# Who empties the PSUM banks of the normalised blocks and of the rows of maxima in an attention and FFN kernel

**Trace summary.** One profiled execution on the slowest core, in us unless ns is written; L12 is line 12 of the kernel. 1 busy time (PEld: TensorE's weight loads), 2 busy tenths in 40 slices (PEclk: granted clock), 3 DMA queues, 4 the chain that ended last, 5 costly groups with the idle time before them and its releaser, 6 DMA issues.

```text
span 637.4 us, 11247 instructions
## 1 busy us (share of the span) xinstructions
PE 606.4 (95%) x4253; PEld 366.0 (57%) x4257; DVE 480.3 (75%) x900; ACT 398.3 (62%) x817; POOL 103.1 (16%) x155
## 2 busy tenths in 40 slices
PE   2899999999999999999999999999998789999996
PEld 2797444446445445445444454463556678988886
DVE  5787999799999999999999999872437446333333
ACT  3363674576878788888888888788775223232331
POOL 3212553301012102021101020113132000000000
PEclk9899999699999999999999999999989899999999
DMA  6979233000231000321000040000000000000000
GB/s 215 331 250 281 67 95 108 0 2 2 56 96 52 1 1 4 89 74 41 2 1 2 1 123 29 2 3 2 1 2 1 1 1 32 2 1 33 2 33 34
DMA packets 24781, 33.02 MB, mean 52 GB/s; under 512 B 3940, under 2 KB 14216, under 8 KB 24712
## 3 DMA queue, kind: packets, MB, share of 16 engines
q1 hardware_dynamic: 24656, 32.29, 16.1%
q10 hardware_dynamic: 72, 0.02, 0.0%
HBM read 21.32 MB, written 10.49 MB: 50 GB/s over the span
## 4 chain that ended last, share of the span: by engine, by line
PE 84%; DVE 8%; ACT 4%; issue 2%; DMA 1%; POOL 0%; DVEq 0%; ACTq 0%; POOLq 0%; SPq 0%
PE psA L1141 20%; PE psT L1125 17%; PE psS L1102 12%; PE psT L1005 12%; PE psS L1005 6%; DVE pmax L831 4%; PE psA L1176 3%; PE psS L1176 3%; PE psS L1110 2%; ACT PR L725 2%; PE psS L1206 1%; PE psT L1055 1%; PE psS L1150 1%; PE psA L1005 1%; DVE hf L935 1%
## 5 line engine op out<-in xcount | busy, mean ns | idle before, releaser
L831 DVE TENSOR_REDUCE pmax<-psS 128x1 f32<-128x512 f32 (+3 forms) x576 | 338.4, 653 | 17.3 <-PE psS L1102 6.5
L725 ACT ACTIVATE PR<-psT 128x512 f32<-128x512 f32 (+3 forms) x640 | 293.9, 543 | 72.7 <-PE psT L1125 70.0
L1125 PE MATMUL psT<-QA,KA 50*128 50x512 f32 (+3 forms) x640 | 202.3, 430 | 1.5 <-ACT PR L725 0.9
L1102 PE MATMUL psS<-KA,QA 48*128 48x512 f32 (+3 forms) x640 | 183.1, 412 | 0.4 <-DVE V L819 0.2
L1125 PEld LDWEIGHTS psT<-QA,KA 50*128 50x128 f32 x640 | 100.1, 187 | 95.5 <-ACT PR L725 85.8
L1141 PE MATMUL psA<-PR,VG 128*32 128x512 f32 (+3 forms) x1280 | 150.3, 548 | 0.0
L1102 PEld LDWEIGHTS psS<-KA,QA 48*128 48x128 f32 x640 | 94.5, 188 | 55.5 <-DVE pmax L831 42.2
L694 ACT ACTIVATE sg<-psT,cols 128x512 f32<-128x512 f32 x32 | 22.1, 690 | 73.1 <-PE psT L1005 44.4
L600 POOL TENSOR_SCALAR_AFFINE_SELECT PR<-PR 128x512 f32<-128x512 f32 x64 | 40.5, 635 | 135.8 <-ACT PR L725 135.6
L1141 PEld LDWEIGHTS psA<-PR,VG 128*32 128x32 f32 x1280 | 26.4, 108 | 41.9 <-issue 32.3
L1005 PE MATMUL psT<-X2h,UGh 128*128 128x512 f32 x96 | 39.1, 407 | 6.8 <-DVE UGl L926 6.8
(11 more groups left out here) (147 smaller groups left out, 745.7 us busy)
## 6 DMA issues: line engine op xcount, KB each, us to landing
scr<-parts SPq DMA_DIRECT2D x16, 512.0 KB, 4.6
QA<-scr SPq DMA_DIRECT2D x96, 64.0 KB, 2.3
KA<-scr SPq DMA_DIRECT2D x96, 64.0 KB, 2.3
xin<-L_attn_X SPq DMA_DIRECT2D x4, 512.0 KB, 7.6
X<-L_attn_X SPq DMA_DIRECT2D x1, 2048.0 KB, 9.3
out<-yst SPq DMA_DIRECT2D x4, 512.0 KB, 3.0
WUG<-L_ffn_W_up SPq DMA_DIRECT2D x1, 1024.0 KB, 5.7
WUG<-L_ffn_W_gate SPq DMA_DIRECT2D x1, 1024.0 KB, 8.2
```

Source lines behind the costliest of these rows:

```text
L725: nc.scalar.activation(PR[:, u % PRING, h, off:BW], psT[:, n % TRING, off:BW], ACT.Exp, scale=float(DH) ** -0.5).then_inc(t_read, 1)
L831: nc.vector.tensor_reduce(pmax[:, TURN_NO[g, i // TPB] % 2, i % TPB, heads[0]:heads[-1] + 1:2, slot], psS[:, S_BANK[S_NO[s]], 0:len(heads) ...
L1102: last = nc.tensor.matmul(bank[:, n * width:(n + 1) * width], QA[at, g % 2, i // TPB, h // 2, i % TPB * P:(i % TPB + 1) * P], KA[at, g % 2 ...
L1125: nc.tensor.matmul(psT[:, T_NO[s] % TRING, off:BW], KA[at, g % 2, h // 2, j * P:(j + 1) * P], QA[at, g % 2, b, h // 2, off:BW], start=True ...
```

**Timings so far.**

- Median time: 640.48 us
- Profiled execution: 639.26 us, its span 637.4 us
- PE (TensorE) busy: 606.4 us, 95% of the span
- DVE (VectorE) busy: 480.3 us, 75%
- ACT (ScalarE) busy: 398.3 us, 62%
- POOL (GpSimd) busy: 103.1 us, 16%
- DVE row maxima, L831: x576, 338.4 us, 17.3 us idle before them
- ACT exponentials, L725: x640, 293.9 us, 72.7 us idle before them
- Granted TensorE clock: 0.98 of full speed

**Reference program.**

```python
x = x + attn(_layernorm(x), ...)      # 16 heads of 16, causal
    Xn = layernorm(X) * ln_g + ln_b
    Q, K, V = heads(Xn @ Wq + bq), heads(Xn @ Wk + bk), heads(Xn @ Wv + bv)
    scores = where(causal, Q @ K.T / sqrt(16), -inf)
    AV = softmax(scores) @ V
    return AV @ Wo + bo
x = x + ffn(_layernorm(x), ...)       # hidden 256, inner 1024
    x = fwht(x * SU_ug) / 64
    h = silu(x @ W_gate.T * s_gate) * (x @ W_up.T * s_up)
    return fwht(h * SU_dp) / 64 @ W_down.T * s_down
```

**Patch.** ScalarE, in place of VectorE, copies the transposed row maxima out of PSUM. For each "norm" step ScalarE copies the whole 128x512 bank into a new SBUF buffer, `normed` (only one, so it waits until GpSimd has finished with the block before). VectorE takes the reciprocals out of that buffer, eight steps of the string later (one step later in the last group), and GpSimd multiplies. GpSimd's multiplication stands at the norm step in its own queue. Banks freed by VectorE are counted on one semaphore (`S_DVE`), those freed by ScalarE on two others, and TensorE waits on the one that fits.

```diff
--- before.py
+++ after.py
@@ -102,6 +102,8 @@
 
 FFN_ROUND = "ududruudd" + "ud" * 4
 LAST_STEPS = "wwqnuwuwxuwyuwduwdouwduwdqdudx" + "udyudruudd" + "ud" * 4 + 2 * FFN_ROUND + "ddr"
+
+RECIP_LAG = 8
 W_STEPS = [0, 1, 2, 3, "down", 4, 5, 6, 7]
 
 
@@ -115,8 +117,12 @@
     units, preps, splits = list(UNIT_LIST), list(range(PREP_ROUNDS)), list(W_STEPS)
     ups, downs = ([(f, k) for f in range(BLOCKS) for k in range(IC)] for _ in range(2))
     outs = list(range(BLOCKS))
-    steps = []
+    steps, late = [], []
     for c in STEPS + LAST_STEPS:
+        for x in late:
+            x[0] -= 1
+        if late and late[0][0] == 0:
+            steps.append(late.pop(0)[1])
         if c == "m":
             s = maxima.pop(0)
             steps.append(s)
@@ -137,6 +143,8 @@
                 steps.append(("fold", n // 2))
         elif c in "tn":
             steps.append(({"t": "rowmaxT", "n": "norm"}[c],) + turns[c].pop(0))
+            if c == "n":
+                late.append([RECIP_LAG if steps[-1][1] < GROUPS - 1 else 1, ("recip",) + steps[-1][1:]])
         elif c == "x":
             steps.append(("xh2", chain[c].pop(0)))
         elif c in "oqy":
@@ -162,6 +170,9 @@
 T_STEPS = [s for s in ORDER if s[0] in ("exp", "prep")]
 S_NO = {s: n for n, s in enumerate(S_STEPS)}
 T_NO = {s: n for n, s in enumerate(T_STEPS)}
+
+
+S_DVE = {s: n + 1 for n, s in enumerate(s for s in S_STEPS if s[0] not in ("rowmaxT", "norm"))}
 
 S_BANK = [n % SRING if s not in TAIL else n % 2 for n, s in enumerate(S_STEPS)]
 
@@ -237,6 +248,7 @@
         mparts = sb("mparts", [P, 2, 2, MROWS, PAIRS, TPB], f32r)
         mrows = sb("mrows", [MROWS * HG * TPB, 2, P], f32r)
         recip = sb("recip", [P, 2, TPB * HG], f32)
+        normed = sb("normed", [P, BW], f32)
 
         a_ops = area(2 * 2 * PAIRS * SEQ * 4)
         QA, _ = put("QA", [P, 2, BLOCKS, PAIRS, BW], f32r, a_ops)
@@ -341,8 +353,8 @@
         rowmax_ready, mparts_ready, mrows_ready = (sem(n) for n in
             ("rowmax_ready", "mparts_ready", "mrows_ready"))
         mrows_in = [sem(f"mrows_in{i}") for i in range(2)]
-        masked, av_done, av_out, recip_ready = (sem(n) for n in
-            ("masked", "av_done", "av_out", "recip_ready"))
+        masked, av_done, av_out, recip_ready, norm_out, o_ready = (sem(n) for n in
+            ("masked", "av_done", "av_out", "recip_ready", "norm_out", "o_ready"))
 
         xre_in, wo_in, xb_ready, wsplit_hi, wsplit = (sem(n) for n in
             ("xre_in", "wo_in", "xb_ready", "wsplit_hi", "wsplit"))
@@ -551,6 +563,18 @@
                 nc.gpsimd.tensor_tensor(out=part[1], in0=whole, in1=part[0].bitcast(f32),
                                         op=ALU.subtract).then_inc(mparts_ready, 1)
 
+            def normalise(g, b):
+
+                n = TURN_NO[g, b]
+                pool.wait_ge(recip_ready, n + 1)
+                v = normed[:, :].rearrange("p (t h n) -> p t h n", t=TPB, h=HG)
+                o = O[:, b * TPB:(b + 1) * TPB, g * HG * DH:(g + 1) * HG * DH]\
+                    .rearrange("p t (h d) -> p t h d", d=DH)
+                nc.gpsimd.tensor_tensor(out=o, in0=v[:, :, :, 0:DH],
+                                        in1=recip[:, n % 2, :].rearrange("p (t h) -> p t h", t=TPB)
+                                        .unsqueeze(3).to_broadcast([P, TPB, HG, DH]),
+                                        op=ALU.mult).then_inc(o_ready, 1)
+
             def fold(q):
 
                 pool.wait_ge(t_read, T_NO["prep", 2 * q + 1] + 1)
@@ -603,12 +627,13 @@
                 elif s[0] == "av" and s[2] == BLOCKS - 1 and s[3] % TPB == TPB - 1 and s[1] < GROUPS - 1:
                     pool.wait_ge(av_done, UNIT_NO[s[1:]] + 1)
                     load_vg(s[1] + 1, s[3] // TPB)
-                elif s[0] == "norm" and s[1] == GROUPS - 1:
-
-                    pool.wait_ge(xre_in, 16)
-                    v = X1[:, s[2] * TPB:(s[2] + 1) * TPB, :]
-                    nc.gpsimd.tensor_tensor(out=v, in0=v, in1=bo_all[:, :].unsqueeze(1)
-                                            .to_broadcast([P, TPB, D]), op=ALU.add).then_inc(xb_ready, 1)
+                elif s[0] == "norm":
+                    normalise(*s[1:])
+                    if s[1] == GROUPS - 1:
+                        pool.wait_ge(xre_in, 16)
+                        v = X1[:, s[2] * TPB:(s[2] + 1) * TPB, :]
+                        nc.gpsimd.tensor_tensor(out=v, in0=v, in1=bo_all[:, :].unsqueeze(1)
+                                                .to_broadcast([P, TPB, D]), op=ALU.add).then_inc(xb_ready, 1)
                 elif s[0] == "oproj" and s[2]:
                     k = s[1] * TPB
                     pool.wait_ge(var2, FFN_BLOCKS.index(s[1]) + 1)
@@ -724,6 +749,23 @@
                         act.wait_ge(av_done, u + 1 - PRING)
                     nc.scalar.activation(PR[:, u % PRING, h, off:BW], psT[:, n % TRING, off:BW],
                                          ACT.Exp, scale=float(DH) ** -0.5).then_inc(t_read, 1)
+                elif s[0] == "rowmaxT":
+                    _, g, b = s
+                    n = TURN_NO[g, b]
+                    act.wait_ge(s_filled, S_NO[s] + 1)
+                    if n >= 2:
+                        act.wait_ge(mrows_in[n % 2], n // 2 * (16 * 2))
+                    nc.scalar.activation(mrows[:, n % 2, :], psS[0:MROWS * HG * TPB, S_BANK[S_NO[s]], 0:P],
+                                         ACT.Copy).then_inc(mrows_ready, 1)
+                elif s[0] == "norm":
+                    n = TURN_NO[s[1:]]
+                    act.wait_ge(s_filled, S_NO[s] + 1)
+                    if n:
+                        act.wait_ge(o_ready, n)
+                    nc.scalar.activation(normed[:, :], psS[:, S_BANK[S_NO[s]], :], ACT.Copy).then_inc(norm_out, 1)
+                    if s[1:] == (GROUPS - 1, FFN_BLOCKS[0]):
+                        act.wait_ge(wo_in, 16)
+                        nc.scalar.activation(Woh[:, :, :], wo_raw[:, :, :], ACT.Copy).then_inc(wsplit_hi, 1)
                 elif s[0] == "avout":
                     _, g, b = s
                     n = TURN_NO[g, b]
@@ -731,9 +773,6 @@
                     if n >= 2:
                         act.wait_ge(s_filled, S_NO[("norm",) + TURNS[n - 2]] + 1)
                     nc.scalar.activation(avT[:, n % 2, :], psA[:, :], ACT.Copy).then_inc(av_out, 1)
-                elif s[0] == "norm" and s[1:] == (GROUPS - 1, FFN_BLOCKS[0]):
-                    act.wait_ge(wo_in, 16)
-                    nc.scalar.activation(Woh[:, :, :], wo_raw[:, :, :], ACT.Copy).then_inc(wsplit_hi, 1)
                 elif s[0] == "oT":
                     hi_from_psum(s, oT_hi, OTh, slice(0, BW))
                 elif s[0] == "x2T":
@@ -836,40 +875,20 @@
             def block_max(g, b):
 
                 n = TURN_NO[g, b]
-                dve.wait_ge(s_read, S_NO["max", g, b * TPB + TPB - 1, len(max_jobs(b * TPB + TPB - 1)) - 1] + 1)
+                dve.wait_ge(s_read, S_DVE["max", g, b * TPB + TPB - 1, len(max_jobs(b * TPB + TPB - 1)) - 1])
                 if n >= 2:
                     dve.wait_ge(mparts_ready, n - 1)
                 nc.vector.tensor_reduce(negmax[:, n % 2, :].rearrange("p (h t) -> p t h", t=TPB),
                                         pmax[:, n % 2, :, :, 0:1 + b],
                                         axis=AX.X, op=ALU.max, negate=True).then_inc(rowmax_ready, 1)
 
-            def max_rows(s):
-
-                _, g, b = s
+            def reciprocals(g, b):
+
                 n = TURN_NO[g, b]
-                dve.wait_ge(s_filled, S_NO[s] + 1)
-                if n >= 2:
-                    dve.wait_ge(mrows_in[n % 2], n // 2 * (16 * 2))
-                nc.vector.tensor_copy(mrows[:, n % 2, :],
-                                      psS[0:MROWS * HG * TPB, S_BANK[S_NO[s]], 0:P])\
-                    .then_inc(mrows_ready, 1)
-                dve.wait_ge(mrows_ready, n + 1)
-                dve.sem_inc(s_read, 1)
-
-            def normalise(s):
-
-                _, g, b = s
-                n = TURN_NO[g, b]
-                dve.wait_ge(s_filled, S_NO[s] + 1)
-                v = psS[:, S_BANK[S_NO[s]], :].rearrange("p (t h n) -> p t h n", t=TPB, h=HG)
+                dve.wait_ge(norm_out, n + 1)
+                v = normed[:, :].rearrange("p (t h n) -> p t h n", t=TPB, h=HG)
                 nc.vector.reciprocal(recip[:, n % 2, :].rearrange("p (t h) -> p t h", t=TPB),
                                      v[:, :, :, DH]).then_inc(recip_ready, 1)
-                dve.wait_ge(recip_ready, n + 1)
-                o = O[:, b * TPB:(b + 1) * TPB, g * HG * DH:(g + 1) * HG * DH]\
-                    .rearrange("p t (h d) -> p t h d", d=DH)
-                r = recip[:, n % 2, :].rearrange("p (t h) -> p t h", t=TPB)\
-                    .unsqueeze(3).to_broadcast([P, TPB, HG, DH])
-                nc.vector.tensor_tensor(out=o, in0=v[:, :, :, 0:DH], in1=r, op=ALU.mult).then_inc(s_read, 1)
 
             def lo_from_psum(s, hi_done, dst, hi, where):
 
```

(28 more changed lines are left out.)

**Outcome.** Run time went up by 1.2%.

The changed kernel took 648.54 us, the median of four executions (644.96 to 651.8); the kernel before, timed beside it, 641.19 us. The ratio is 1.0124, with a 95% interval of 1.007 to 1.0178. The profiled execution took 647.08 us. The ratios leave out executions more than 1.5% above the fastest of the same kernel (12 of these 71) while the medians and clocks here hold them, so that a ratio can be higher than the quotient of the medians.

The account below looks back on a forecast made before the run. The prediction took VectorE to set the pace up to about 400 us, with ScalarE some 15 points behind. It summed 640.5 - 5 (half the gain kept) + 0.5 (GpSimd's queue and longer last chain) to about 636 us, range 627 to 645.

Parts of the forecast that it names:

- VectorE sets the pace up to about 400 us: Attention to about 400 us: work taken off VectorE, about 0.8 us a turn over some 13 turns, saves 10 us at most.
- Half of the gain given back: Attention: ScalarE's added copies hold up the next exponentials and TensorE, giving back half the gain and leaving -5 us.
- The costs of the single operations: Moved operations: ScalarE's block copy 607 ns and maxima copy about 0.3 us, GpSimd's multiplication about 0.6 us.
- +0.5 us: GpSimd's multiplication queued before diagonal masks, and last group's chain to output projection about 1.3 us longer: +0.5 us for both.
- The way to 648 us that was named: TensorE waits about 1 us at each of 32 ScalarE copies, masks behind GpSimd's normalisation: 10 us gained, some 18 lost.

Follow-up runs that it names:

- the last group alone: Against the kernel before, only the last group's blocks copied by ScalarE and multiplied by GpSimd, and the row maxima copied by ScalarE: 648.17 us, ratio 1.0146.
- the maxima alone: Against the kernel before, only the copy of the row maxima moved to ScalarE, all blocks normalised by VectorE: 643.34 us, ratio 1.0076.

**Why the prediction was wrong.**

The forecast was 636 us, within 2% of before at a chance of 0.86, with a range of 627 to 645 us; 648.5 us lies outside the range and on the other side of the 641.2 us of before.

**The main cause.** The 7.4 us are mostly a lower TensorE clock, and it comes with the change of the last group's blocks. Changing these four blocks and the maxima alone gave 648.2 us; putting the whole last group back in the changed kernel gave 642.4 us. The clock of the changed kernel was 0.966 as a mean over its four executions, against 0.977 over 71 of the kernel before. What that is worth can be read from the kernel before itself, whose spans go from 632.2 us at a clock of 0.990 to 643.4 us at 0.969: 0.53 us for each 0.001 (0.51 by a straight line through all 71). So 0.011 is 5.9 us of the 7.4, as an estimate. The other 1.5 to 2 us are waits. Within the last group the runs point at GpSimd: with only the multiplication given back to VectorE, and ScalarE's copies left in place, the kernel took 642.3 us. In the profiled executions, one of each kernel, all four kernels with GpSimd's product in the last group had a clock of 0.90 between 425 and 530 us, and the seven without it 0.93 to 0.97. Over all timed executions, 26 with it had a mean clock of 0.969 and a median of 646.7 us, 56 of changed kernels without it 0.975 and 643.0 us.

**"VectorE sets the pace up to about 400 us": wrong, and the step that made the forecast a gain.** It was read from 76.95 busy us of 80 on VectorE, while TensorE's 79.75 of 80 was set aside as a modelled number. It should have been the other way round. The change took 3 us off VectorE between 240 and 320 us, and the 320 exponentials between 216 and 400 us took 183.9 us before and 184.5 after. With the row maxima cut to half their columns off the diagonal, 96 us of VectorE's work were gone, these exponentials took 183.7 us and the kernel 640.2 us. VectorE kept up with TensorE and did not hold it up: its idle time before the maxima had been 17.3 us, and grew to 104.5 with the lighter maxima. The chain of work that ended last, in the kernel before, had hinted at this, with 84% on PE and 8% on DVE.

**"Half of the gain given back" by ScalarE's copies: no gain to give back.** The costs of the single operations were right (641 and 262 ns on ScalarE, 621 ns on GpSimd against 0.6 us forecast). In the three earlier groups, where maxima and exponentials alternate, the copies cost little: with those groups and the maxima changed and the last group as before, the kernel was 1.2 us longer than before at the same clock (the clock's share taken out by the 0.51 us above).

**"+0.5 us" for GpSimd's queue and the last group's longer chain: the term that was mis-sized.** The chain itself was forecast well: in the second block it takes 2.17 us from the end of the block's transposes to the end of its product, in place of 0.74, against 1.3 us more forecast. But the term counted waits alone, and too few of them: a redundant ScalarE copy at each of the four last blocks cost 1.3 us at the same clock, with TensorE idle for 0.5 us behind one of them, since only three banks of exponentials are ahead. And the sum had no term for the clock, which was 5.9 us.

**The way to 648 us that was named** (TensorE waiting 1 us at each of 32 copies, masks behind GpSimd) met the time by luck: between 155 and 400 us TensorE was busy for 243.93 of 245 us, and for 243.90 before, so there were no such waits.

**What was thought on the way and fell.** That TensorE's wait for the finished block brings the clock down: with the transposes for the projection one to three steps later in the order that wait was gone and the kernel took 651.7 us at a clock of 0.968; with the wait made by three more multiplications on VectorE, 3.3 us in all, it took 643.1 us at 0.974.

**What stays open.** Why the clock is lower with GpSimd's product isn't shown. With it GpSimd's bias addition of 2.4 us also moves behind the product, in the second block from 444 to 446 us in the kernel before, over as the product begins, to 452 to 454 in the changed one, and no run parts the two. TensorE was busy for 3.51 of 4 us where the clock fell and for 3.52 where, with the product on VectorE, it did not. The Trainium skill, page "TensorE: Matmul & The Clock Gate", section "Part 1: The HAM clock gate", says that the gate goes by how busy the array has been and knows two rates; the two rates are what these traces show, and the busy time as the profile models it does not tell these two cases apart. The executions of one kernel also differ: with the product on VectorE eight of twelve had a clock of 0.978 to 0.980 and four had 0.964 to 0.975, and the kernel with the copy on VectorE and the product on GpSimd, at 645.8 us, has an interval of its ratio (1.0025 to 1.0098) that overlaps those without the product. Their mean times, 644.6 and 643.7 us, are less than 1 us apart. At the same clock the kernel with the product on VectorE was 2.4 us longer than before, the changed one 1.8. So the tie to GpSimd rests on the clocks of all kernels together, not on one pair of runs, and it is likely rather than shown; that the last group's change lowers the clock stands firmer. The half clock at 158.5 us in the changed kernel's profile was also in that of the kernel with the last group put back, whose median was 642.4 us, and in neither of those with the last group alone or the maxima alone; it is not what sets the times apart.

**What to carry to other kernels.**

Where two engines are both over 95% busy, ask which of them would be idle if the other were faster: the chain that ended last and the idle time before the groups give a hint, and a run in which one of them has far less to do settles it (here 96 us less work on VectorE, 1 us of time). Price work that moves into a stretch where TensorE has little slack by the granted clock as well as by the waits, as far as runs of the same kernel let you; a fall of 0.011 was 5.9 us here, four times the waits. Compare kernels at the same clock, from many executions of each, before a difference of 1% is laid on a wait.

**What the runs showed of the hardware.**

The time of this kernel follows its granted clock closely: over 71 executions of the same program, clocks from 0.956 to 0.990 went with times from 652.5 to 633.9 us.

VectorE was held up once beside GpSimd when both read from SBUF. In the kernel with the product on VectorE, the multiplication out of `normed` and `recip` took 424 ns at the least, 425 in the middle and 2127 once, and the long one began half a microsecond after a GpSimd addition and ended 0.3 us after it:

```profile
L898 DVE TENSOR_TENSOR O<-normed,recip x4: 424/425/2127, 423.4 to 485.6; 128x256 f32<-128x256 f32 x4
```

```profile
472.77 2.13 DVE L898 TENSOR_TENSOR O<-normed,recip 128x256 f32<-128x256 f32 x1
```

```profile
472.26 2.35 POOL L637 TENSOR_TENSOR X<-X,bo_all 128x1024 f32<-128x1024 f32 x1
```

The Trainium skill, page "SBUF — State Buffer", section "Who interferes with whom", says that a VectorE instruction with two SBUF inputs contends with a GpSimd instruction that reads SBUF, and that this contention is an exclusive lock; the trace agrees, with 2.13 us in place of 0.42. The old form, with the block in PSUM, took 423 to 425 ns in all of its sixteen cases in the kernel before. With the last group as before it took 0.42 us in the middle of a GpSimd addition:

```profile
475.06 2.36 POOL L639 TENSOR_TENSOR X<-X,bo_all 128x1024 f32<-128x1024 f32 x1
...
475.40 0.42 DVE L911 TENSOR_TENSOR O<-psS,recip 128x256 f32<-128x256 f32 x1
```
